# Turned fp32 down products with routing weights as scalars, 22 full expert units, regrouped selections, distances in bank pairs and a first attention seeded in PSUM

### What is the reference?

```python
# 1 causal linear attention
xn = layernorm(x) * ln_g + ln_b
q, k, v = split(xn @ w_qkv + b_qkv); k = k * sigmoid(xn @ w_gate + b_gate)
q, k = elu(q) + 1, elu(k) + 1
x = layernorm(x + (tril(q @ k.T) @ v) / (sum(q * cumsum(k)) + 1e-6) @ w_proj + b_proj)
# 2 eight experts of one 128x128 matrix, the best two of each token, weighted
x = layernorm(x + top2_weighted(x @ expert_weights[e]))
# 3 attention of 16 heads of 8 lanes by distances
sq = |Q|^2 + |K|^2 - 2 Q K.T
W = (1e-4 + sqrt(max(sq, 0))) ** -2
x = layernorm(x + (G * (W @ V / (1e-4 + sum(W)))) @ W_out.T + b_out)   # input normalised first
# 4 eight gated experts, 352 hidden lanes, the best two of each token with weights cw
h = silu(x @ W1[e].T) * (x @ W3[e].T)
x = layernorm(x + sum_e cw[:, e] * (h @ W2[e].T))
```

### What does the change do?

Block 1: the biases of gate, q, k and of the denominator are first put into PSUM by products with a row of ones, v and the output projection are one product with a matrix multiplied beforehand on the chip, and the identity and the causal mask are made by GpSimd and not loaded. The reciprocal deviations of the first two norms come from a root on ScalarE and a reciprocal on VectorE in place of GpSimd's power. Block 3: all selections of rounded parts and remainders come before the products with the norms, two heads share a pair of banks, and VectorE clips each pair in one instruction of 128x1024; ScalarE clips none. Block 4: 22 units of 128 lanes; in six of them 32 lanes belong to the last expert of the half, so that a unit has two down groups. The down products are fp32 with h as the stationary operand, tokens come out on partitions, and the routing weight of a token is a scalar of `scalar_tensor_tensor` on VectorE. The splitting of h, the transposition, store and reading back of the weights, and GpSimd's multiplications are gone. Rounding of the gate and up weights is cut into 11 pieces of 512 columns: two by ScalarE, two by VectorE, seven by GpSimd, which also makes all the remainders. The down weights are not rounded. Most loads are renamed, joined or reordered.

```diff
+UNITS = E * HID // P
+TURN = UNITS // 2
 REST = HID % P
...
+PART = P - REST
+PIECES = UNITS // 2
...
+    turn, j = divmod(u, TURN)
+    last = GATHER * turn + GATHER - 1
+    if j >= 3 * (GATHER - 1):
+        return [(last, (j - 3 * (GATHER - 1)) * P, 0, P)]
+    k, ch = divmod(j, 3)
+    if ch < 2:
+        return [(GATHER * turn + k, ch * P, 0, P)]
+    return [(GATHER * turn + k, 2 * P, 0, REST), (last, 2 * P + k * PART, REST, PART)]
...
+        first_slots, slot_banks = (bank[4], bank[5]), {1: bank[6], 2: bank[7], 3: bank[3]}
+        avT_banks, av_banks = bank[2:6], (bank[0], bank[1], bank[7], bank[2])
...
-            sp.wait_ge(s["cwT"], 1)
-            sp.dma_start(shares_dram.rearrange("e t p -> (e t) p"), cwT[:]).then_inc(s["shares"], 16)
-            sp.wait_ge(s["shares"], 16)
...
+            pool.affine_select(ident, unit[:], pattern=[[1, P]], compare_op=ALU.is_equal, fill=0.0, base=0,
+                               channel_multiplier=-1).then_inc(s["consts"], 1)
+            pool.affine_select(causal, unit[:], pattern=[[1, P]], compare_op=ALU.is_ge, fill=0.0, base=0,
+                               channel_multiplier=-1).then_inc(s["consts"], 1)
...
-            rstd_of(pool, 0).then_inc(s["rstd0"], 1)
...
+            pool.tensor_copy(sel_lanes[:], sel_lanes_raw[:]).then_inc(s["selections"], 1)
...
+            def remainders(piece):
+                lanes = columns_of_piece(piece)
+                if piece in HIGHS_ACT:
+                    pool.wait_ge(s["w_high_act"], HIGHS_ACT.index(piece) + 1)
+                elif piece in HIGHS_DVE:
+                    pool.wait_ge(s["w_high_dve"], HIGHS_DVE.index(piece) + 1)
                 else:
+                    pool.wait_ge(s[f"in_gu{piece // 3}"], 16)
+                    pool.tensor_copy(gu_high[:, lanes], gu_raw[:, lanes]).then_inc(s["w_high_pool"], 1)
+                    pool.wait_ge(s["w_high_pool"], piece + 1 - len(HIGHS_ACT) - len(HIGHS_DVE))
+                pool.tensor_tensor(gu_low[:, lanes], gu_raw[:, lanes], gu_high[:, lanes].bitcast(F32), ALU.subtract
                                    ).then_inc(s["w_low"], 1)
-            for u in BY_POOL:
...
-                pool.wait_ge(s["silu"], u + 1)
-                pool.tensor_tensor(silu[u % RING][:], silu[u % RING][:], share_of(u), ALU.mult
-                                   ).then_inc(s["weighed"], 1)
...
+            for piece in range(8):
+                remainders(piece)
+            last_heads()
+            pool.wait_ge(s["shifted1"], 1)
+            pool.tensor_tensor(route[1]["exps"][:], euler[:], route[1]["shifted"][:], ALU.pow).then_inc(s["exp1"], 1)
+            for piece in range(8, PIECES):
...
+            act.preload_act_table_set("sqrt_and_others")
+            act.wait_ge(s["in_x"], 16)
+            deviations(0, "stats0", "std0")
             act.preload_act_table_set("exp_and_others")
...
-            round_weights(HIGHS_ACT[:1])
...
-            def clip(head):
-                act.wait_ge(s["d_p"], head + 1)
-                nc.scalar.activation(w[:, head, :], d_banks[head % 4][:], ACT.Relu, scale=-2.0).then_inc(s["u_act"], 1)
...
+            def root(i):
+                act.wait_ge(s["u"], i + 1)
+                pair = w[:, 2 * i:2 * i + 2, :]
+                nc.scalar.activation(pair, pair, ACT.Sqrt).then_inc(s["dist"], 1)
+            for i in range(PAIRS):
+                root(i)
...
-                    nc.scalar.activation(h_high[v % RING][0:n, :], h[v % RING][0:n, :], ACT.Copy).then_inc(s["h_high"], 1)
...
+                nc.vector.reciprocal(rden[:, t:t + 1], ctx_banks[t][:, D:D + 1]).then_inc(s["den"], 1)
...
+                dve.wait_ge(s["d_p"], i + 1)
+                nc.vector.tensor_scalar(w[:, 2 * i:2 * i + 2, :], d_pairs[i % 4], -2.0, 0.0, ALU.mult, ALU.max
+                                        ).then_inc(s["u"], 1)
...
+            def weigh(e):
+                dve.wait_ge(s["down_p"], LAST_OF[e] + 1)
+                for t in range(TILES):
+                    if e:
+                        dve.wait_ge(s["y"], TILES * (DONE.index(e) - 1) + t + 1)
+                    nc.vector.scalar_tensor_tensor(y[:, t, :], y_of(e, t), cw[:, t, e:e + 1], y[:, t, :] if e else x3[:, t, :],
...
+                    nc.vector.tensor_tensor(cw[:], r["picked"][:], spread(r["inverse"][:], E), ALU.mult).then_inc(s["cw"], 1)
...
+                if u >= ROUTE and weighed < E and LAST_OF[DONE[weighed]] + DOWN < u:
+                    weigh(DONE[weighed])
+                    weighed += 1
+            for e in DONE[weighed:]:
+                weigh(e)
...
-                    nc.vector.tensor_tensor(h_low[v % RING][0:n, :], h[v % RING][0:n, :], h_high[v % RING][0:n, :].bitcast(F32),
-                                            ALU.subtract).then_inc(s["h_low"], 1)
...
+            pe.wait_ge(s["in_bgqk"], 16)
+            pe.wait_ge(s["ones"], 3)
+            for i, out in enumerate((gate_bank, q_bank, k_bank)):
+                mm(out[:, 0:SEQ], b_gqk[:, i * D:(i + 1) * D], ones_row[:], start=True, stop=False)
+            keep_busy(BUSY[2], 6)
...
+            for out, i, sem in ((gate_bank, 0, "gate_p"), (q_bank, 1, "q_p"), (k_bank, 2, "k_p")):
+                mm(out[:, 0:SEQ], w_gqk[:, i * D:(i + 1) * D], xnT[:], start=False, stop=True).then_inc(s[sem], 1)
...
+                mm(ctx_banks[t][:, 0:D + 1], ones_row[:, 0:P], eps_row[:], start=True, stop=False)
...
+                pe.wait_ge(s["keys_high" if side else "lanes_high"], 1)
+                for g in range(GROUPS):
+                    group = slice(g * SLOT, (g + 1) * SLOT)
+                    mm(slots_of(g, side), sel_lanes[group, side, 0, :], lanes_high[group, side, :],
+                       start=g == 0 or side == 0, stop=False)
+                pe.wait_ge(s["lanes_low"], side + 1)
+                for g in range(GROUPS):
+                    group = slice(g * SLOT, (g + 1) * SLOT)
+                    mm(slots_of(g, side), sel_lanes[group, side, 1, :], lanes_low[group, side, :], start=False, stop=False)
...
+            pe.wait_ge(s["norms"], 1)
+            for g in range(GROUPS):
+                for side in range(2):
+                    mm(slots_of(g, side), sel_norms[:, side * GROUPS + g, :], norms[:], start=False,
+                       stop=g == 0 or side == 1).then_inc(s["slots_p"], 1)
...
+            def distances(pair):
+                g, i = divmod(pair, 2)
+                for head in (2 * i, 2 * i + 1):
+                    lanes = slice(head * SLOT, (head + 1) * SLOT)
+                    for kt in range(TILES):
+                        last = mm(d_pairs[pair % 4][:, head % 2, kt * SEQ:(kt + 1) * SEQ],
+                                  slots[lanes, g, 1, kt * P:(kt + 1) * P], slots[lanes, g, 0, :], start=True, stop=True)
+                last.then_inc(s["d_p"], 1)
+            pe.wait_ge(s["slots_dve"], 1)
+            for pair in range(PAIRS):
+                if pair < 4:
+                    pe.wait_ge(s["slots_act"], (1, 1, 4, 3)[pair])
+                else:
+                    pe.wait_ge(s["u"], pair - 3)
+                distances(pair)
...
+                if u == DOWN:
+                    pe.wait_ge(s["in_down"], 16)
+                    pe.wait_ge(s["rstd4"], 1)
+                    pe.wait_ge(s["x3"], TILES)
                 if u >= DOWN:
                     v = u - DOWN
-                    e, ch = divmod(v, NCH)
-                    n, lanes = size_of(v), columns_of(v)[2]
-                    if e == 3 and ch == 0:
-                        pe.wait_ge(s["cwT"], 1)
-                    if v == FIRST:
-                        pe.wait_ge(s["wy"], 1)
-                    if v < SPLIT:
-                        pe.wait_ge(s["h_low"], v + 1)
-                        start, stop = (ch == 0, ch == NCH - 1) if v < FIRST else (v == FIRST, v == SPLIT - 1)
-                        three(down_of(e), D, n, (moe_high[0:n, lanes], moe_low[0:n, lanes]),
-                              (h_high[v % RING], h_low[v % RING]), start, stop).then_inc(s["down_p"], 1)
-                        continue
-                    if v == SPLIT:
-                        pe.wait_ge(s["wy"], HALF)
                     pe.wait_ge(s["h"], v + 1)
-                    for t in range(TILES):
-                        mm(r4[t], h[v % RING][0:n, t * P:(t + 1) * P], moe_raw[0:n, lanes], start=v == SPLIT, stop=False)
-            pe.wait_ge(s["sums"], 1)
-            for t in range(TILES):
-                mm(r4[t], sums[:, t * P:(t + 1) * P], ident, start=False, stop=True).then_inc(s["r4_p"], 1)
+                    for e, _, at, n in parts_of(v):
+                        if v == FIRST_OF[e] and e >= 4:
+                            pe.wait_ge(s["y"], TILES * (e - 3))
+                        for t in range(TILES):
+                            last = mm(y_of(e, t), h[v % RING][at:at + n, t * P:(t + 1) * P],
```

(127 more changed lines are left out.)

482 lines of the change are left out of this document (167 added, 315 removed).

### Where does the old version spend its time?

The page is one execution under the profiler, slowest core; times in us unless marked ns, Lnnn a source line. Parts: engine busy times, 40 slices in busy tenths (PEclk is TensorE's granted clock), DMA queues, the critical chain, the costliest instruction groups (busy, mean ns, idle before and its releaser), DMA issues.

```text
span 113.1 us, 1727 instructions; the slowest of 8 cores (105.2 to 113.1 us)
## 1 busy us (share of the span) xinstructions
PE 95.4 (84%) x596; PEld 81.3 (72%) x596; DVE 76.5 (68%) x206; ACT 63.6 (56%) x110; POOL 44.4 (39%) x44
## 2 busy tenths in 40 slices
PE   4869969997799989999998189975999946998950
PEld 4759956695366667999744089964999946997950
DVE  3506465978614789999988863789955406689952
ACT  2217601699526999999999285372426513436510
POOL 2214020001999900589401970799000031845500
PEclk9999999999965555579999976998568885568888
DMA  1899999960000000000000000000000987000001
GB/s 48 160 285 263 390 323 315 349 245 3 0 0 0 0 0 9 0 0 0 0 0 0 0 6 0 0 0 0 0 9 0 70 202 234 7 0 0 0 6 46
DMA packets 3782, 8.40 MB, mean 74 GB/s; under 512 B 685, under 2 KB 2077, under 8 KB 3390
## 3 DMA queue, kind: packets, MB, share of 16 engines
q1 hardware_dynamic: 3342, 7.76, 23.7%
q10 hardware_dynamic: 432, 0.54, 2.4%
HBM read 8.15 MB, written 0.14 MB: 73 GB/s over the span
## 4 chain that ended last, share of the span: by engine, by line
PE 63%; DVE 14%; issue 7%; ACT 6%; DMA 5%; POOL 3%; DVEq 0%; SPq 0%; POOLq 0%
PE bank L890 15%; PE bank L1092 6%; PE bank L1094 5%; PE bank L1093 5%; DMA sb_consts<-consts 5%; PE bank L1002 4%; PE bank L1044 4%; DVE sb_h_low L858 3%; PE bank L991 3%; PE bank L947 3%; DVE sb_o L790 2%; PE bank L988 2%; POOL sb_silu L405 2%; PE bank L1136 2%; PE bank L893 2%
## 5 line engine op out<-in xcount | busy, mean ns | idle before, releaser
L890 PE MATMUL bank<-sb_idle_high 128*128 128x256 f32 x164 | 27.7, 329 | 1.5 <-DVE sb_idle_high L585 1.5
L890 PEld LDWEIGHTS bank<-sb_idle_high 128*128 128x128 f32 x164 | 25.3, 232 | 2.2 <-DVE sb_idle_high L585 1.5
L395 POOL TENSOR_TENSOR sb_moe_low<-sb_moe_raw,sb_moe_high 128x1088 fp32r<-128x1088 f32 (+2 forms) x8 | 19.7, 2483 | 6.8 <-ACT sb_moe_high L464 6.8
L563 ACT ACTIVATE sb_silu<-bank 128x256 f32<-128x256 f32 (+1 forms) x23 | 8.8, 383 | 14.2 <-PE bank L1094 12.9
L858 DVE TENSOR_TENSOR sb_h_low<-sb_h,sb_h_high 128x256 fp32r<-128x256 f32 (+1 forms) x19 | 13.2, 692 | 4.0 <-ACT sb_h_high L571 4.0
L1092 PE MATMUL bank<-sb_x_high,sb_moe_high 128*128 128x256 f32 (+1 forms) x44 | 14.4, 326 | 0.0
L1094 PE MATMUL bank<-sb_x_high,sb_moe_low 128*128 128x256 f32 (+1 forms) x44 | 14.2, 324 | 0.0
L1093 PE MATMUL bank<-sb_x_low,sb_moe_high 128*128 128x256 f32 (+1 forms) x44 | 14.2, 323 | 0.0
L850 DVE TENSOR_TENSOR sb_h<-bank,sb_silu 128x256 f32<-128x256 f32 (+1 forms) x23 | 9.5, 415 | 6.4 <-POOL sb_silu L405 3.8
L733 DVE TENSOR_SCALAR sb_w<-bank 128x512 f32<-128x512 f32 x14 | 8.6, 682 | 4.5 <-PE bank L1002 4.5
L1092 PE MATMUL bank<-sb_h_high,sb_moe_high 128*128 128x256 f32 (+1 forms) x19 | 7.3, 385 | 4.9 <-DVE sb_h_low L858 4.9
(11 more groups left out here) (210 smaller groups left out, 188.1 us busy)
## 6 DMA issues: line engine op xcount, KB each, us to landing
sb_moe_raw<-w_moe SPq DMA_DIRECT2D x2, 1088.0 KB, 11.7
sb_moe_raw<-w_moe SPq DMA_DIRECT2D x1, 1152.0 KB, 15.6
sb_share<-shares SPq DMA_DIRECT2D x4, 256.0 KB, 7.9
sb_moe_raw<-w_moe SPq DMA_DIRECT2D x1, 960.0 KB, 17.6
sb_w_exp<-w_exp SPq DMA_DIRECT2D x1, 512.0 KB, 8.7
sb_share_mixed<-shares SPq DMA_DIRECT2D x1, 288.0 KB, 8.0
sb_rows<-rows ACTq DMA_DIRECT2D x1, 264.0 KB, 6.3
sb_sel_norms_raw<-sel_norms SPq DMA_DIRECT2D x1, 260.0 KB
```

The lines of the kernel that those rows point to most:

```text
L395: pool.tensor_tensor(moe_low[:, lanes], moe_raw[:, lanes], moe_high[:, lanes].bitcast(F32), ALU.subtract).then_inc(s["w_low"], 1)
L563: nc.scalar.activation(silu[u % RING][0:n, :], gu_banks[u % 4][0:n, 0:SEQ], ACT.Silu).then_inc(s["silu"], 1)
L890: mm(bank[at][:, 0:SEQ], idle_high[:, 0:P], idle_high[:], start=True, stop=True)
```

### What were the times without the change?

| what | value |
|---|---|
| the three timed runs | 113.66 us median, 112.87 to 115.01 |
| the profiled execution, its slowest core | span 113.1 us, granted TensorE clock 0.819 |
| spans of the 8 cores | 105.2 to 113.1 us |
| busy: PE, DVE, ACT, POOL | 95.4, 76.5, 63.6, 44.4 us |
| of PE: multiplications by zeros (L890) | 27.7 us, 164 instructions |
| 31.0 to 46.0 us (slots, distances): PE busy, clock | 14.58 us, 0.54 |
| 71.0 to 79.4 us (block 4 begins): PE busy, clock | 6.24 us, 0.92 |
| 79.4 to 88.3 us: PE busy, clock | 8.90 us, 0.69 |
| 88.3 to 94.2 us: PE busy, clock | 3.55 us, 0.78 |
| 94.2 to 104.5 us: PE busy, clock | 9.93 us, 0.62 |
| 108.6 to 113.1 us (last layer norm, store) | PE busy 0.52 us |
| idle of PE before the first product of a down group, for the remainder of h | 4.9 us in all |

### Did it help?

The kernel now needs 4.1% less time.

The changed kernel takes 109.0 us (108.89 to 109.31) against 113.94: the ratio is 0.9587, with a 95% interval of 0.9517 to 0.9657. The forecast was 106.0 us with a range of 101.5 to 110.5. The kernel is faster and the time lies in the range, but the gain is 4.9 us where 7.7 were forecast, and it is made up otherwise.

What follows compares the result with a forecast made beforehand. Bounds: dependent steps up to 31 us, slots and distances up to 46, TensorE with its waits in block 4 from 71 to 108.6. 113.7 - 2.5 (start) - 1.5 (block 3) - 3.5 (block 4) gives about 106.0 us, range 101.5 to 110.5.

Steps and rivals of the forecast that it cites:

- 3.5 us for this: Block 4: 38 us with the tail shrink to about 35 before the last norm, a gain of 3.5 us.
- 2 us of starting waits and 2 us of low clock: Block 4: added to the new products' 30 to 33 us at high clock, giving about 35 before the last norm.
- about 6 us for the weights read back: Block 4: waits for the weights read back that go, about 6 us, 3.71 of them in one gap.
- The sum of the products: Block 4: gate and up products 16.8 us, first unit about 1, down products 11.7 plus up to 3.2; 30 to 33.
- 0.53 was assumed: Block 4: sixteen fp32 instructions of four units take 2.13 us, so 0.53 a unit and 11.7 us for 22 units.
- up to 3.2: Block 4: the six second down groups cost up to 3.2 us more.
- the new products are more work than the old ones: Block 4: new products take 30 to 33 us at high clock, more than the old, but the waits go.
- 2.5 us off the start: Start, up to the third norm: constants no longer loaded, rounding moved and a shorter feature chain take 2.5 us off.
- the load of the constants that is gone: Start: the first transposes wait for this load until 6.5 us; it is no longer loaded, part of the 2.5 us.
- the 1.00 us of weight rounding on ScalarE: Start: rounding of 1.00 us ahead of the third norm's roots moves behind them, part of the 2.5 us.
- Block 3 was forecast 1.5 us shorter: Block 3: roots come about 2 us forward, but TensorE's zeros before the weighted sums are not shortened, so 1.5 us.
- all sixteen in at most 10 us: Block 3: VectorE clips all sixteen heads in pairs in at most 10 us, starting as early and running through.

### Why the kernel became faster by 4% and not by 7%

**The main cause** of the gain is that TensorE no longer waits in block 4, which fell from 37.8 to 30.65 us on the slowest core, and from 34.8 to 30.65 in the median of the eight. One core of the old kernel kept the full clock there and shows the waits by themselves: 34.3 us, with TensorE busy for 27.5. The changed kernel has TensorE busy for 30.67 of 30.70 us at a granted clock of 1.00. The old kernel waited for three things:

- Near the middle, for routing weights that were stored (3.21 us on this core) and read back (3.19 us). With only the read back taken out of the old kernel, the block took 31.6 us on each of the four cores with a usual granted clock.
- For h to be split on ScalarE and VectorE. With only the splitting taken out, it took 29.8 to 33.1 us; with both out, 27.6 to 29.2. Late in the block GpSimd multiplied the weights into silu beside this, and VectorE's subtractions of 0.42 us took 0.62 to 0.97.
- At the beginning, for VectorE, which was held while GpSimd computed the last remainders of the down weights. Two subtractions of h took 2.72 and 1.71 us there on the slowest core, where the same ones took 0.42 and 0.41 at other times. With the splitting out, TensorE still stood still for 1.9 us there (2.3 before), and a product of 128x16 took 2.46 us. The changed kernel does not round the down weights, so this work is gone. No run took it out alone, so its share is not shown apart.

Behind the waits the products of most cores came every 0.21 us for a while in place of 0.12 to 0.13. On the slowest core this low clock, with a high pace that was 0.13 on two cores and 0.12 on the others, makes the last 3.5 us of the 37.8. Some of the 7.2 us is thus owed to the profiled execution and not to the change; the median moved by 4.2.

**The forecast took 3.5 us for this and it was 7.2.** The step that was mis-sized is the 4 us that the forecast added to the new kernel's products, "2 us of starting waits and 2 us of low clock": neither came. By the traces the old starting waits hung on the remainders of the down weights, which the change drops. Its "about 6 us for the weights read back" were a stretch of 5.9 us in which TensorE was busy for 3.55; taking the read back out brought about 3 us. The sum of the products was close, in part by luck. A down group took 0.44 us where 0.53 was assumed, a figure read from a core whose high pace was 0.13, and the second group of six units cost 0.64 us and delayed the next product by 0.19 more, so 5.0 us where "up to 3.2" was said. It was right that the new products are more work than the old ones: the old kernel with the read back and the splitting removed is 1.5 to 3 us shorter in this block than the new one, although it still waits at the beginning.

**The forecast took 2.5 us off the start, and the start became 4.7 us longer on the slowest core.** This step failed. It counted the load of the constants that is gone (5.26 us in the chain) and did not count what TensorE does there instead: three products that put the biases into PSUM with a single row. They took 2.85 us themselves on four of the eight cores, and there all products until 14 us stayed at the low pace: six products of zeros took 1.58 us where they took 0.71 before. On the other four the high pace came at 7 to 8 us, and the third norm still came no sooner than before (its first value at 26.4 to 26.7 us against 25.4 to 27.8). With the same three products over all 128 rows, of zeros, the high pace came by 7.6 us on every core and the kernel took 106.4 us in place of 109.0. With the products left out, the first value of the third norm came at 24.4 to 25.6 us, and the two executions in which every core had a granted clock above 0.9 took 103.7 and 104.1 us. So about 2.6 us went with the late high pace and about 2.5 with the products themselves. The Trainium skill, "TensorE: Matmul & The Clock Gate", section "What's actually happening", says that the low state is the default and activity releases it, and that the moment varies with where in a free-running window the first product falls, by half a microsecond. The cores agree that it varies, as four of the eight had the high pace early with the same program; by the durations it varied more than that, from about 7 to 14 us.

The forecast also counted on the 1.00 us of weight rounding on ScalarE that was moved away from the roots of the third norm. It brought 0.2 us: from the last expert product to the first normalised value of block 3 it was 4.16 us and is 3.94. The sums on TensorE and VectorE were nearly as long and took its place.

**Block 3 was forecast 1.5 us shorter and is 3.3 us shorter, and it could have been 7.** The forecast let VectorE clip two heads in one instruction, all sixteen in at most 10 us, and this came: they are clipped in 9.14 us, and the last root came 3.5 us earlier relative to the start of the block. But then GpSimd, which now makes eight pieces of remainders of the gate and up weights ahead of its own heads, meets VectorE: an addition of 0.69 us took 1.14 and a product of 0.69 took 2.41, each ending 0.55 us after GpSimd's instruction. VectorE's chain of reciprocals sets the end of this stretch, so TensorE waited before its sums and lost the high pace there. With seven pieces in place of eight, and nothing else changed, the kernel took 105.45 us: 3.5 us of the expected gain had gone there. The forecast had no term for two engines that hold each other up, neither for this one nor for the one that the change removes. In the old kernel a VectorE product at the end of this block took 2.37 us beside a remainder of the down weights and takes 0.24 now, so some 2.1 of the 3.3 us are owed to that, which no run separates:

```profile
61.82 5.21 POOL L395 TENSOR_TENSOR sb_moe_low<-sb_moe_raw,sb_moe_high 128x1152 fp32r<-128x1152 f32 x2 [6.77 <-ACT sb_moe_high L464]
...
62.16 2.37 DVE L790 TENSOR_TENSOR sb_o<-sb_o,sb_gates 128x64 f32<-128x64 f32 x1
```

The Trainium skill, "SBUF — State Buffer", section "SBUF: two separate sides", says that VectorE and GpSimd share a pair of ports as an exclusive lock, and that the later one is held for the whole instruction of the other. The traces agree: each of the two VectorE instructions began while GpSimd's ran and ended 0.55 us after it, nearly its own 0.69 us.

So it is luck that the time came out in the range: errors of opposite sign met, +7.2 us at the start, -1.8 in block 3 and -3.7 in block 4.

### What carries over to other kernels?

A wait of TensorE can cost more than its length, as the products behind it can run at half the pace (here 4.6 to 6.7 us of waits and up to 3.5 us of lower clock): look for the stretch at 0.21 us behind each gap, and on all cores, since the slowest sets the time. When work goes to GpSimd "for free", look at which VectorE instructions run at the same time and whether they are in the chain: a VectorE instruction that takes several times as long as its twin elsewhere is the sign. Products of a single row that only set up an accumulation are costly at the start of a kernel; over all rows they cost half as much here. Placing them where TensorE is already at full pace was not tried.

### What was not expected of the hardware?

- The granted clock of the profile is 1.00 in the first stretches of both kernels (in the changed kernel from 5.4 to 9.8 us too), but a product of zeros moves the chain by 0.24 to 0.26 us there and by 0.12 later. At the start of these executions the durations tell the pace, and the column does not.
- Two down groups of one unit, of 96 and 32 rows, did not run beside each other: eight fp32 instructions took 1.08 us, 0.135 each, against 0.11 in a unit with one group of 128 rows.
- The same program differs by 6 us between cores (100.9 to 107.5), and 3.8 us of that arise in the first 15 us.
